# State space layer of an eight-layer kernel: unrolled code, plain fp32 products, mixing matrix a chunk ahead, causal mask and skip on TensorE

### Which function is being tuned?

```python
x = x + _L1_attn_b_ref(_layernorm(x, axis=-1), norm_scale, in_proj_w, ...)
...
def _L1_attn_b_ref(x, ...):      # 4 heads of 128, state of 128, 4 taps
    residual = x
    h = x * jax.lax.rsqrt(jnp.mean(x * x, axis=-1, keepdims=True) + RMS_EPS) * norm_scale
    proj = h @ in_proj_w         # gate 512, ssm_in 512, dt 4, B 128, C 128
...
    ssm_in = silu(causal depthwise convolution of ssm_in + conv_bias)
    dt = jax.nn.softplus(dt_raw + dt_bias)
    A = -jnp.exp(A_log)
...                              # by chunks, cum = cumsum(A * dt) in each
    y_intra[i] = sum over j <= i of exp(cum[i] - cum[j]) * (C[i] . B[j]) * dt[j] * x[j]
    state_local = sum over j of exp(cum[end] - cum[j]) * dt[j] * B[j] x[j]
    state = exp(cum[end]) * state + state_local
    y_inter[i] = exp(cum[i]) * C[i] . state_at_start
    y_ssd = y_intra + y_inter + D * ssm_in
    return residual + (y_ssd * silu(gate)) @ out_proj_w
```

### Which lines change?

The loops become straight code. The first block takes mean and variance in two parts (8 and 24 tiles), works out the root mean square from the variance instead of squaring every row, and writes the doubly normalized rows in one pass; features are kept once, in fp32, and GpSimd adds the inner residual tile by tile. In the second block every product is plain fp32. The causal mask becomes a bf16 product that adds into the row bank, the skip a product with a diagonal matrix that adds into the bank of the turned y. The mixing matrix of the next chunk is made in this chunk, straight from PSUM; the output product goes to the bank of the state product (ps_s). ScalarE takes the first convolution tap, the scaling of y_inter, the copy of B and the exponentials with their bias; VectorE takes the gate from GpSimd.

```diff
-        hT_all = [sb(f"hT_all_{part}", [P, KD, T], F32R) for part in ("hi", "lo")]
-        w_parts = [sb(f"w_in_{part}", [P, KD, PROJ], F32R) for part in ("hi", "lo")]
+        hT_all = sb("hT_all", [P, KD, T], F32)
+        skip = sb("skip", [P, NH, P], F32)
...
+            PARTS = ((0, 8), (8, NT))
...
+                for n in range(NPAIR):
+                    features(n)
+                    if n == 1:
+                        pe.wait_ge(scaled, START + KD)
+                    if n >= 1:
+                        times(n - 1)
+                times(NPAIR - 1)
...
-                with act.Fori(0, NT // 2) as i:
-                    for par in range(2):
-                        n = 2 * i + par
-                        act.wait_ge(h_ready, START + n + 1)
-                        act.wait_ge(squared, START + 2 * i)
-                        nc.scalar.activation(square[:, par, :], one_tile(h_all, n), ACT.Square,
-                                             accum_out=rms[:, 0, bass.ds(n, 1)]).then_inc(squared, 1)
...
+                def features(n):
+                    act.wait_ge(hT_psum, START + n + 1)
+                    nc.scalar.copy(hT_all[:, :, 2 * P * n:2 * P * n + 2 * P], ps_t[n % 4][:].rearrange("p (k n) -> p k n", k=KD)).then_inc(hT_ready, 1)
...
+                    nc.gpsimd.tensor_scalar(skip[:, h, :], ident[:], skip_c[:, h:h + 1], None, ALU.mult).then_inc(skip_ready, 1)
...
+                        nc.gpsimd.tensor_scalar(x_res[:, t, :], x_res[:, t, :], kept[:, 0, t:t + 1], kept[:, 1, t:t + 1], ALU.mult, ALU.add).then_inc(x_kept, 1)
...
+                    step.done(nc.vector.tensor_tensor(rms[:, 0, at], mv[:, at, 1], rstd[:, 2, at], ALU.mult))
+                    step.wait()
+                    step.done(nc.vector.tensor_tensor(rms[:, 3, at], rms[:, 0, at], rstd[:, 2, at], ALU.mult))
+                    step.wait()
+                    nc.vector.tensor_scalar(rms[:, 1, at], rms[:, 3, at], RMS_EPS, None, ALU.add).then_inc(ms_ready, 1)
+                    step.done(nc.vector.tensor_scalar(kept[:, 0, at], rstd[:, 2, at], 1.0, None, ALU.add))
+                    nc.vector.scalar_tensor_tensor(kept[:, 1, at], mv[:, at, 0], -1.0, rstd[:, 2, at], ALU.mult, ALU.mult).then_inc(kept_ready, 1)
+                    v.wait_ge(root_ready, START + i + 1)
...
+                    step.done(nc.vector.tensor_tensor(rms[:, 0, at], rms[:, 4, at], rstd[:, 2, at], ALU.mult))
...
+                        ins = nc.vector.tensor_scalar(hn[:, n % 4, tl, :], x_res[:, t, :], mv[:, t, 0:1], rms[:, 0, t:t + 1], ALU.subtract, ALU.mult)
...
+                statistics(0)
+                scales(0)
+                for n in range(2):
+                    normalize(n)
+                v.wait_ge(w_landed, START + 16)
                 v.wait_ge(landed, START + 16 * LOADS)
                 for k in range(KD):
                     nc.vector.tensor_scalar(w_in[:, k, :], w_in[:, k, :], norm_c[:, k:k + 1], None, ALU.mult).then_inc(scaled, 1)
+                for n in range(2, 4):
+                    normalize(n)
+                statistics(1)
+                scales(1)
+                for n in range(4, NPAIR):
+                    normalize(n)
...
-                        nc.vector.tensor_copy(hT_all[0][:, :, tokens], hT[:, a]).then_inc(kept, 1)
-                        v.wait_ge(kept, START + 4 * i + 2 * a + 1)
-                        nc.vector.tensor_tensor(hT_all[1][:, :, tokens], hT[:, a], hT_all[0][:, :, tokens].bitcast(F32), ALU.subtract)\
-                          .then_inc(kept, 1)
...
-                            mm = three(nc, ps_p[unit % 2][:], [w[:, k, col:col + P] for w in w_parts],
-                                       [h[:, k, bass.ds(hh * HALF, HALF)] for h in hT_all], k == 0, k == KD - 1)
+                            mm = nc.tensor.matmul(ps_p[unit % 2][:], w_in[:, k, col:col + P], hT_all[:, k, HALF * hh:HALF * hh + HALF],
+                                                  start=(k == 0), stop=(k == KD - 1))
...
-                    pe.wait_ge(cum_c_ready, START + n + 1)
-                    for h in range(NH):
-                        mm = nc.tensor.transpose(ps_r[:, P * h:P * h + P], cum_c[:, h:h + 1].to_broadcast([P, P]), ident[:])
-                    mm.then_inc(row_psum, 1)
...
-                        pe.wait_ge(x_done, START + n)
-                    else:
-                        pe.wait_ge(x_done, START + n - 1)
...
+                    pe.wait_ge(b_ready, START + n)
+                    pe.wait_ge(mix_ready, START + n)
...
+                        at = ps_r[:, P * h:P * h + P]
+                        nc.tensor.matmul(at, cum[:, n, h:h + 1].to_broadcast([P, P]), ident[:], start=True, stop=False)
+                        mm = nc.tensor.matmul(at, ident_b[:], causal_k[:], start=False, stop=True)
+                    mm.then_inc(row_psum, 1)
...
+                def from_state(n):
...
+                    nc.tensor.matmul(ps_i[:], cT[:, par, tok], state[:].rearrange("p h d -> p (h d)"), start=True, stop=True).then_inc(inter_psum, 1)
+                def to_state(n):
...
+                    if n >= 2:
+                        pe.wait_ge(x_done, START + n - 1)
                     nc.tensor.matmul(ps_s[:], b_tok[:], x_end[:].rearrange("p h d -> p (h d)"), start=True, stop=True).then_inc(local_psum, 1)
+                def within(n):
                     pe.wait_ge(mix_ready, START + n + 1)
                     pe.wait_ge(xdt_ready, START + n + 1)
+                    pe.wait_ge(y_ready, START + n)
                     for h in range(NH):
                         mm = nc.tensor.matmul(ps_y[:, P * h:P * h + P], mix[:, h, :], x_dt[:, h, :], start=True, stop=True)
                     mm.then_inc(intra_psum, 1)
+                def turn(n):
+                    par, tok = place(n)
+                    pe.wait_ge(y_ready, START + n + 1)
+                    pe.wait_ge(xdt_ready, START + min(n + 2, NT))
+                    for h in range(NH):
+                        at = ps_x[:, P * h:P * h + P]
+                        nc.tensor.matmul(at, y_tok[:, h, :], ident[:], start=True, stop=False)
+                        mm = nc.tensor.matmul(at, skip[:, h, :], xs[:, par, h, tok], start=False, stop=True)
+                    mm.then_inc(yT_psum, 1)
+                def output(n):
+                    pe.wait_ge(zT_ready, START + n + 1)
+                    pe.wait_ge(state_ready, START + states_left(min(n + 1, NT - 1)))
+                    pe.wait_ge(x_done, START + n)
+                    for h in range(NH):
+                        mm = nc.tensor.matmul(ps_s[:, 0:D], zT[:, h, :], w_out[:, h, :], start=(h == 0), stop=(h == NH - 1))
+                    mm.then_inc(out_psum, 1)
+                for c in range(CH):
+                    project(0, c)
+                spread(0)
+                for n in range(NT):
+                    if with_state(n):
+                        from_state(n)
+                    if leaves_state(n):
+                        to_state(n)
+                    within(n)
+                    if n + 1 < NT:
+                        spread(n + 1)
+                    if n >= 1:
                         output(n - 1)
+                    if n // CH + 1 < NHALF:
+                        project(n // CH + 1, n % CH)
+                    turn(n)
+                output(NT - 1)
...
+                        nc.scalar.activation(acc[:, tile % 2, :], u[:, hh % 2, tile, 0:HALF], ACT.Identity,
+                                             bias=conv_b[:, tile:tile + 1], scale=conv_w[:, tile, 0:1]).then_inc(tap_ready, 1)
...
+                        ins = nc.scalar.activation(y_in[:, h, :], ps_i[:, P * h:P * h + P], ACT.Copy, scale=dec_in[:, n, h:h + 1])
...
+                        ins = nc.scalar.activation(decay[:, h, :], ps_r[:, P * h:P * h + P], ACT.Exp, bias=cum_neg[:, n, h:h + 1])
...
+                for c in range(CH):
+                    project(0, c)
+                chunk_inputs(0)
+                for n in range(NT):
+                    if with_state(n):
+                        read_state(n)
+                    if n + 1 < NT:
+                        chunk_inputs(n + 1)
+                    if n // CH + 1 < NHALF:
+                        project(n // CH + 1, n % CH)
...
-                    nc.vector.tensor_tensor(cb[:], ps_b[:, P:2 * P], upper[:], ALU.mult).then_inc(cb_ready, 1)
...
+                    nc.vector.tensor_tensor(mix[:], decay[:], ps_b[:, P:2 * P].unsqueeze(1).to_broadcast([P, NH, P]), ALU.mult).then_inc(mix_ready, 1)
...
+                    nc.vector.tensor_tensor(x_res[:, n, :], x_res[:, n, :], ps_s[:, 0:D], ALU.add).then_inc(x_done, 1)
...
+                    nc.vector.tensor_tensor(zT[:], ps_x[:].rearrange("p (h d) -> p h d", h=NH), gate[:, par, :, tok], ALU.mult).then_inc(zT_ready, 1)
...
+                for c in range(CH):
+                    convolve(0, c)
+                inputs(0)
+                for n in range(NT):
+                    if leaves_state(n):
```

(186 more changed lines are left out.)

250 lines of the change are left out of this document (96 added, 154 removed).

### Where does the old version spend its time?

How to read it: one execution, slowest core, us unless ns; L and a number is a source line. 1 busy time by engine, 2 the same in 40 slices (tenths; PEclk the granted TensorE clock), 3 DMA queues, 4 the chain that set the end, 5 groups by cost and what they waited for, 6 DMA issues and landing times. The chain is left out here.

```text
span 4295.1 us, 60933 instructions
## 1 busy us (share of the span) xinstructions
PE 3294.5 (77%) x20044; PEld 2111.1 (49%) x20044; DVE 2321.7 (54%) x5418; ACT 1619.3 (38%) x3324; POOL 1339.3 (31%) x1543
## 2 busy tenths in 40 slices
PE   5889889789879999979978998984551677774452
PEld 2344445468734444548843444544451555554352
DVE  3666667232266676732247666757323666667421
ACT  1454546333235555643325555551111322221110
POOL 5324241032312222132222122123673221124573
PEclk8899999999979999989988999995775598995676
DMA  4222131100033223100033232213675000003576
GB/s 125 53 53 56 39 71 31 44 0 0 10 74 75 51 55 75 31 1 0 0 69 64 42 75 56 50 44 107 155 164 131 0 1 0 0 1 135 128 164 178
DMA packets 249284, 258.64 MB, mean 60 GB/s; under 512 B 34768, under 2 KB 224336, under 8 KB 248656
## 3 DMA queue, kind: packets, MB, share of 16 engines
q1 hardware_dynamic: 223024, 215.45, 20.0%
q0 software_dynamic: 24576, 37.77, 5.1%
q10 hardware_dynamic: 1440, 2.36, 0.4%
HBM read 167.44 MB, written 86.84 MB: 59 GB/s over the span
## 5 line engine op out<-in xcount | busy, mean ns | idle before, releaser
L681 DVE TENSOR_REDUCE attn_m<-attn_ps_a 128x1 f32<-128x512 f32 (+3 forms) x1920 | 1110.0, 629 | 348.0 <-PE attn_ps_a L523 205.4
L611 ACT ACTIVATE attn_probs<-attn_ps_s 128x512 f32<-128x512 f32 (+2 forms) x1920 | 941.5, 562 | 404.3 <-PE attn_ps_s L455 324.7
L455 PE MATMUL attn_ps_s<-attn_qs,attn_ks 99*128 99x512 bf16 (+3 forms) x2304 | 696.9, 333 | 127.8 <-ACT attn_probs L611 68.9
L523 PE MATMUL attn_ps_a<-attn_ks,attn_qs 96*128 96x512 bf16 (+3 forms) x2304 | 728.7, 338 | 20.6 <-DVE attn_m L681 13.0
L414 POOL TENSOR_SCALAR_AFFINE_SELECT attn_probs<-attn_probs 128x512 f32<-128x512 f32 x384 | 247.3, 649 | 1062.4 <-ACT attn_probs L611 1058.8
L473 PE MATMUL attn_ps_o<-attn_probs,attn_v_aug 128*32 128x512 f32 (+3 forms) x4608 | 457.2, 516 | 4.4 <-POOL attn_probs L414 4.4
L455 PEld LDWEIGHTS attn_ps_s<-attn_qs,attn_ks 99*128 99x128 bf16 x2304 | 209.5, 98 | 482.3 <-ACT attn_probs L611 187.8
L526 PE MATMUL attn_ps_a<-causal_q,ident_b 128*128 128x128 bf16 x1536 | 316.4, 225 | 0.0
L523 PEld LDWEIGHTS attn_ps_a<-attn_ks,attn_qs 96*128 96x128 bf16 x2304 | 227.8, 99 | 149.6 <-DVE attn_m L681 55.1
L884 POOL TENSOR_TENSOR mlp_mid_lo<-mlp_whole,mlp_mid_hi 128x512 fp32r<-128x512 f32 x128 | 164.1, 1287 | 393.4 <-ACT mlp_mid_hi L901 393.4
L473 PEld LDWEIGHTS attn_ps_o<-attn_probs,attn_v_aug 128*32 128x32 f32 x4608 | 123.5, 112 | 246.5 <-issue 199.7
(11 more groups left out here) (284 smaller groups left out, 6373.2 us busy)
## 6 DMA issues: line engine op xcount, KB each, us to landing
stacks<-attn_cq SPq DMA_DIRECT2D x96, 384.0 KB, 2.4
attn_qs<-stacks SPq DMA_DIRECT2D x576, 64.0 KB, 3.7
attn_ks<-stacks SPq DMA_DIRECT2D x270, 128.0 KB, 4.1
moe1e_w_gu<-in_gate_up SPq DMA_DIRECT2D x64, 192.0 KB, 3.3
moe2e_w_gu<-in_gate_up SPq DMA_DIRECT2D x64, 192.0 KB, 3.4
moe_rows<-moe_rows SPq DMA_DIRECT2D x16, 640.0 KB, 4.5
moe_sums<-moe_zeros SPq DMA_DIRECT2D x2, 4224.0 KB, 17.9
moe_sums<-x_res SPq DMA_DIRECT2D x2, 4096.0 KB, 14.2
```

The costliest lines, as they stand in the source:

```text
L455: mm = nc.tensor.matmul(bank[:, w * i:w * i + w], ks[r][0:KALL, h, 128 * kt:128 * kt + 128], qs[r][0:KALL, c, h, q0 - 512 * c:q0 - 512 * c ...
L523: mm = nc.tensor.matmul(bank[:, w * i:w * i + w], qs[r][0:KSUM, qt // 4, h, 128 * (qt % 4):128 * (qt % 4) + 128], ks[r][0:KSUM, h, k0:k0 + w],
L611: nc.scalar.activation(to, of, ACT.Exp, scale=DH ** -0.5).then_inc(p_ready, 1)
L681: nc.vector.tensor_reduce(to, of, AX.X, ALU.max, negate=False).then_inc(mine(u), 1)
```

### How long did it take before?

| what | us |
|---|---|
| median of three runs | 4292.84 |
| profiled execution: its own time, and its span | 4296.88, 4295.1 |
| state space layer, in the span | 3298 to 3870 |
| first block | 3298 to 3407 |
| second block | 3407 to 3870 |
| TensorE, VectorE busy in the whole span | 3294.5, 2321.7 |
| TensorE, VectorE busy in the second block | 364.2, 297.1 |

### Did it help?

Run time went down by 2.3%.

| | before | after |
|---|---|---|
| median of the runs, us | 4292.65 (4292.16 to 4302.13) | 4197.21 (4186.15 to 4201.58) |
| profiled execution and its span, us | 4296.88, 4295.1 | 4201.58, 4199.9 |
| layer's start to its first projection (first block), us | 3298.5 to 3407.9: 109.4 | 3305.1 to 3370.0: 64.9 |
| first projection to the next layer (second block), us | 3407.9 to 3871.4: 463.5 | 3370.0 to 3773.5: 403.5 |
| next layer to the end, us | 423.7 | 426.4 |

The ratio of after to before is 0.9769, 95% interval [0.9745, 0.9792]: 95 us less. In the profiled executions the layer loses 104.5 us, 44.5 in its first block and 60.0 in its second. The rest differs by 9 us the other way in layers whose code is the same; in all the profiles here the layer starts between 3297.6 and 3306.8 us.

What follows compares the result with a forecast made beforehand. TensorE was taken to bound the chunk part: 400 us of starts plus 30 make 430, 33 us less. With 39 us less in the first part, 72 us less together gives 4221 us, range 4190 to 4270.

Steps and rivals of the forecast that it cites:

- First block, forecast 70 us: State space layer before its first projection: fused normalization, unsplit features and earlier statistics take 109 us to 70, 39 less.
- The wait ahead of the B transpose goes: Chunk part: another PSUM bank for the output product and an early mixing matrix remove TensorE's largest wait, 61 us.
- Plain products cost 25 us in the projections: Chunk part: a projection of 128 features goes from six starts, 1.4 us, to two, 1.7 us, 80 times.
- 2.4 us more per chunk for turning y and the masked rows, 400 us of starts in all: Chunk part, TensorE: turning y goes from 0.43 to 2.0 us, masked rows to about 1.3; starts sum to 400 us.
- 30 us for filling, draining and leftover waits: Chunk part: allowance added to TensorE's 400 us of starts, giving 430 us, 33 less than before.
- VectorE stays off the path: Chunk part: VectorE loses about 3 us of work per chunk and does not set the time.
- A denser TensorE holds the full clock: Chunk part: with fewer waits TensorE should hold the full clock, against a granted 0.89 before.
- The strongest way to the other side: Chunk part: waits still break TensorE's stream, clock near 0.8, part 530 us, kernel 4321 us; chance of slower 0.09.

### Why was the prediction right?

The kernel went from 4292.65 to 4197.21 us, 95 us less, ratio 0.9769 [0.9745, 0.9792]; 4221 us was forecast in a range of 4190 to 4270. The direction and the mechanism held; the gain came out 23 us larger. In the profiled executions the second block gained 27 us and the first 5.5 us more than forecast, and layers whose code is the same took 9 us more.

**Main cause.** In the second block of the state space layer (chunks of 128 tokens) each engine works through its program in a fixed order, and VectorE's convolution stood between TensorE and its next inputs. The output product wrote to the PSUM bank that the next chunk's B and C need, and the residual addition that frees this bank came behind the convolution: 61.3 us of waits ahead of the B transpose before the change, none after. Reordering the old kernel's TensorE, VectorE and ScalarE programs alone, with its split products and all old VectorE operations, shortened this block from 463.5 to 407.2 us; the whole change brought it to 403.5. The old order put back into the changed kernel made it 489.3 us. The rest of the gain is the first block (normalization, features, step sizes), 109.4 to 64.9 us, where one of two normalizing passes went, the statistics no longer wait for the weights, and TensorE starts 8.5 us after the layer does, not 52.8; this part is read from the two traces, and no run changed it alone.

**Point by point.**

- *First block, forecast 70 us: 64.9.* Right, and mostly for the stated reason by the two traces: passes that followed one another set the time, and all of the gain lies ahead of TensorE's first transposes, 9.6 us of it in statistics that no longer wait for the loads. The pipeline behind them gained nothing in sum: from the first transposes to the end of the block it took 56.6 us before and 56.4 after. There a gap of 7.2 us for the second part's statistics uses up what was saved, such as 3.8 us in two small VectorE operations of the tail: 1.36 and 2.97 us while GpSimd subtracted weights, 0.23 and 0.29 us now that GpSimd is idle there. The prediction gave no terms for the 70 us, so where it had 5 us too many stays open.
- *The wait ahead of the B transpose goes, since the output product has its own bank and the mixing matrix is made early.* It went, and with the old order put back into the changed kernel it returned, 3.65 us in each of the 14 chunks with a convolution. But this account was not complete. With the order changed on TensorE and VectorE alone the old kernel gained only 24.5 us, because ScalarE, which applied Silu to the convolution before it emptied the projection banks, made TensorE wait 36.3 us for the same convolution; the wait for the mixing matrix grew as well, from 8.4 to 25.1 us. Moving the Silu behind the emptying gave another 31.8 us, with the wait for the mixing matrix then at 38.7 us. The prediction had not named ScalarE's order as a part of the cause.
- *Plain products cost 25 us in the projections.* Right: with split passes in the changed kernel, low parts left out and their preparation not paid, the block took 25.1 us less, 378.4 us.
- *2.4 us more per chunk for turning y and the masked rows, 400 us of starts in all.* Nearly right: 1.79 us and 1.27 us against 0.43 and 0.43 before, 2.2 us more; TensorE is busy for 397 us in all.
- *30 us for filling, draining and leftover waits.* This is the term that was mis-sized. TensorE is idle for 6 us of 403, so the block took 403.5 us and not 430. No row stood behind the allowance; after the first chunk the new order leaves TensorE no wait until the last, busy for 371 of 371 us from 3397 to 3768 us.
- *VectorE stays off the path.* Nearly: 79.7 us of added VectorE work lengthened the block by 9.5 us, through the last convolution of each half.
- *A denser TensorE holds the full clock.* In the second block, yes: granted clock 1.00 with 397 of 403 us busy, 0.89 before with 364 of 463. The busy share alone does not tell the clock, though. In the first block TensorE was busy for 31.26 of 31.30 us, from 3329.4 to 3360.7 us, in transposes and step-size products, and the clock stayed at 0.50, the lower level of 1.2 GHz; with the projections of the second block it rose, and stood at 1.00 from 3374 us on. The Trainium skill, in TensorE: Matmul & The Clock Gate, section "Part 1: The HAM clock gate", says that the default state is throttled and activity releases the throttle. The second block agrees; in the first the clock stayed low under a stream without gaps, and no run here shows why.
- *Straight code* alone was worth 16.3 us of the second block in the old kernel, in one execution. Straight code and the new order were not run together without the rest.
- *The strongest way to the other side*, 530 us at a clock near 0.8, did not come about; the old order with the larger TensorE work was the nearest to it, 489.3 us at 0.94, and it left the kernel 0.4% faster than before.

**Where the room went.** The old kernel with the new order alone and the whole change differ by 3.7 us in this block, 407.2 and 403.5, yet the changed one has by estimate some 88 us more TensorE starts at full clock: 25 for the plain projections and 70 for turning y and the rows (32 chunks of 2.2 us), less 7 for products with the state, which it leaves out at the start and the end of each sequence (16 records of 0.43 us). That work filled waits that the order alone had left (TensorE idle for 65 of 407 us, 38.7 of them for the mixing matrix; 6 and 0.8 after), and the rest of it the time lost to the lower clock, 0.93 against 1.00. By difference, the other edits of this block together, the mixing matrix a chunk ahead, fewer VectorE operations, mask and skip on TensorE, plain products and straight code, bought about 4 us beyond the order, from one profile of each. Which of them paid and which cost was tried for the plain products (25.1 us of cost) and straight code only.

### What carries over to other kernels?

When several engines work in program order, look for the long operation that stands in front of short ones that others wait for, and follow the wait through every engine: moving it on two of three engines gave 24.5 us, on the third another 31.8. Once TensorE's stream is dense, sum its starts at the full clock and add only the gaps that can be named, not a round allowance. After that point work moved onto TensorE shows in full, as the plain products did here: 25.1 us. Do not read the clock from the busy share alone: here one stretch without gaps had the full clock and another half of it.

### What did the runs show of the hardware?

- Two VectorE operations on 128x128 elements took 1.36 and 2.97 us while GpSimd ran its two operations on the weights (from 3393.26 us, 6.34 us in all), and 0.23 and 0.29 us when GpSimd stood idle. The second one ended at 3399.75 us, 0.15 us behind GpSimd's. A third, which took one operand from PSUM, took 0.29 us beside the same GpSimd operations (at 3395.06 us) and 0.29 us without them. The Trainium skill, in SBUF — State Buffer, section "SBUF: two separate sides", says that VectorE and GpSimd share a port pair as an exclusive lock that is held for a whole instruction. The trace agrees in that VectorE came free when GpSimd did.
- At the full clock of 2.4 GHz the starts of rounded fp32r products of 512 columns lie 0.23 us apart and those of plain fp32 ones 0.86 us. Three rounded passes in place of a plain product took 25.1 us off 80 projections. The Trainium skill, in FP8 and Floating Point Precision, section "TensorE Precision Notes", counts four passes for true fp32. The trace agrees: 0.86 us is close to four times 0.23.
